# Split queries and keys laid into their rows by SBUF-to-SBUF transfers in place of a store and loads through memory

## The edit

The DRAM tensor parts_dram, its three stores, three key loads and six query loads go away. In their place twelve transfers read PARTS and write KU or QS directly: six of keys and six of queries, each with 128 source rows of 512 bytes laid into 16 rows of 8 x 512 bytes. They are issued part by part: three key and three query transfers when part 0 is written, two and two when part 1 is, one and one when part 2 is. The waits for the readers of KU and QS of earlier blocks now stand ahead of the first of them. ScalarE writes part 0 of the next block when these transfers have landed, where it waited for the stores before.

```diff
--- before.py
+++ after.py
@@ -237,7 +237,6 @@
         TURN = [MI, OB, AB[0], AB[1]]
         XB, HB, YB = [MI, OB], [AB[0], AB[1], AB[2], CS[0]], [CS[1], CS[2]]
 
-        parts_dram = nc.dram_tensor("parts_dram", [BUFS, 2, 3, P, T], BF16, kind="Internal").ap()
         max_dram = nc.dram_tensor("max_dram", [BUFS, 64, T], BF16, kind="Internal").ap()
         xs0 = nc.dram_tensor("xs0", [NEXP * REGION, D], F32, kind="Internal").ap()
         ys0 = nc.dram_tensor("ys0", [TILES0 * FT, D], F32, kind="Internal").ap()
@@ -250,7 +249,7 @@
         e_qkps, e_cos, e_qkrot, e_sin, e_qk = (event("e_qkps"), event("e_cos", 2, 0), event("e_qkrot", 1, 0),
                                                event("e_sin", 2, 0), event("e_qk"))
         e_split = event("e_split", 4)
-        e_pout, e_qs, e_ku = event("e_pout", 3, by=16), event("e_qs", 6, by=16), event("e_ku", 3, by=16)
+        e_qs, e_ku = event("e_qs", NT, by=16), event("e_ku", NT, by=16)
         e_km = event("e_km", 2, 4)
         e_vps, e_v = event("e_vps"), event("e_v")
         e_amm, e_amax = event("e_amm", *AUNITS), event("e_amax", *AUNITS)
@@ -460,26 +459,19 @@
                         keep_x(i - 2)
                     if s1:
                         b, o = i + 2, (ph + 2) % 3
-                        wait(sp, e_split, L, b)
-                        wait(sp, e_qs, L, b - 3)
-                        wait(sp, e_ku, L, b - 3, own=w_sp)
-                        for part in range(3):
-                            sp.dma_start(parts_dram[o, :, part].rearrange("q p t -> p q t"),
-                                         PARTS[:, part, :].rearrange("p (q t) -> p q t", q=2)
-                                         ).then_inc(e_pout.sem, 16)
-                        wait(sp, e_pout, L, b, own=w_sp)
-
-                        wait(sp, e_km, L, b - 1, own=w_sp)
-                        for t0, n in ((0, 3), (3, 2), (5, 1)):
-                            src = parts_dram[o, 1, TERMS_K[t0]:TERMS_K[t0] + n]
-                            sp.dma_start(KU[PAIR * t0:PAIR * (t0 + n), :, :].rearrange("p c t -> p (c t)"),
-                                         src.rearrange("a (r c) t -> (a r) (c t)", c=NC8)).then_inc(e_ku.sem, 16)
                         wait(sp, e_cmm, L, b - 3)
                         wait(sp, e_amm, L, b - 3, own=w_sp)
-                        for t in range(NT):
-                            sp.dma_start(QS[PAIR * t:PAIR * (t + 1), o, :, :].rearrange("p c t -> p (c t)"),
-                                         parts_dram[o, 0, TERMS_Q[t]].rearrange("(r c) t -> r (c t)", c=NC8)
-                                         ).then_inc(e_qs.sem, 16)
+                        wait(sp, e_km, L, b - 1, own=w_sp)
+                        for part in range(3):
+                            wait(sp, e_split, L, b, (1, 3, 4)[part])
+                            for t in range(NT):
+                                if TERMS_K[t] == part:
+                                    sp.dma_start(KU[PAIR * t:PAIR * (t + 1), :, :].rearrange("p c t -> p (c t)"),
+                                                 PARTS[:, part, T:2 * T]).then_inc(e_ku.sem, 16)
+                            for t in range(NT):
+                                if TERMS_Q[t] == part:
+                                    sp.dma_start(QS[PAIR * t:PAIR * (t + 1), o, :, :].rearrange("p c t -> p (c t)"),
+                                                 PARTS[:, part, 0:T]).then_inc(e_qs.sem, 16)
 
                 def load_gb(b):
 
@@ -667,7 +659,8 @@
                     if s1 and s == 4 - L:
 
                         wait(act, e_qk, L, i + 2)
-                        wait(act, e_pout, L, i + 1)
+                        wait(act, e_qs, L, i + 1)
+                        wait(act, e_ku, L, i + 1)
                         nc.scalar.activation(PARTS[:, 0, :], QK[:, :], ACT.Copy).then_inc(e_split.sem, 1)
                     if s == 1 and L == 1 and (not isinstance(i, int) or i + 3 < NB):
                         weigh(i + 3)
```

## The computation

```python
# layer 0 attention                                # layer 1 attention
q = apply_rope(x @ Wq.T + bq) * scale              q, k = query @ Wq.T * hd**-0.5, query @ Wk.T
k = apply_rope(x @ Wk.T + bk)                      w = softmax(q @ k.T)          # 2 maps a head
attn = softmax(where(mask, -1e5, q @ k.T))         attn = rmsnorm((w0 - lam * w1) @ v) * subln_w
x = x + ga * (attn @ v) @ Wo.T                     x = x + ga * attn @ Wo.T
x = x + gb * moe_top2(norm(x))                     x = x + gb * moe_top1(norm(x))
```

## The kernel as it stood

| what | before |
|---|---|
| median of 3 runs | 2488.13 us (2488.03 to 2491.45) |
| profiled execution: time, span | 2482.36 us, 2480.4 us |
| TensorE matmul busy | 1943.3 us (78%) |
| VectorE busy | 1708.2 us (69%) |
| ScalarE busy | 1356.6 us (55%) |
| GpSimd busy | 1328.3 us (54%) |
| hardware DMA queue | 157680 packets, 165.87 MB, 23.8% of 16 engines' span |
| chain that ended last | PE 36%, DVE 18%, DMA 14%, issue 12%, ACT 7%, SPq 7%, POOL 6% |

### Profiler output for the unedited kernel

How to read it: one execution, slowest core, us unless ns; L and a number is a source line. 1 busy time by engine, 2 the same in 40 slices (tenths; PEclk the granted TensorE clock), 3 DMA queues, 4 the chain that set the end, 5 groups by cost and what they waited for, 6 DMA issues and landing times.

```text
span 2480.4 us, 52415 instructions
## 1 busy us (share of the span) xinstructions
PE 1943.3 (78%) x16390; PEld 1247.7 (50%) x16391; DVE 1708.2 (69%) x4514; ACT 1356.6 (55%) x2969; POOL 1328.3 (54%) x1808
## 2 busy tenths in 40 slices
PE   3678778787877569996588888888888888888453
PEld 1455555555555359996244444444444444444232
DVE  3567777777777432221689999889999999997222
ACT  1245554455555334443377777777777777776311
POOL 1145555555555521112247777777767777665645
PEclk6799998889999879998599999999999999999766
DMA  6122322222222123442222222222222222221143
GB/s 188 50 75 67 84 83 65 81 70 84 66 83 80 48 92 123 121 127 76 51 56 75 80 71 69 74 76 79 68 69 78 75 79 64 60 70 44 49 146 115
DMA packets 172250, 199.26 MB, mean 80 GB/s; under 512 B 32158, under 2 KB 135918, under 8 KB 172016
## 3 DMA queue, kind: packets, MB, share of 16 engines
q1 hardware_dynamic: 157680, 165.87, 23.8%
q0 software_dynamic: 14336, 30.50, 4.0%
HBM read 120.11 MB, written 79.27 MB: 80 GB/s over the span
## 4 chain that ended last, share of the span: by engine, by line
PE 36%; DVE 18%; DMA 14%; issue 12%; ACT 7%; SPq 7%; POOL 6%; ACTq 0%; POOLq 0%; DVEq 0%
DVE MX L1345 8%; PE CS L838 5%; PE OB L855 5%; PE CS L1027 5%; PE AB L816 5%; PE AB L1015 4%; DMA max_dram<-MTS 3%; DMA QS<-max_dram 3%; SPq L480 3%; DMA parts_dram<-PARTS 3%; ACT PT L702 3%; DMA QS<-parts_dram 2%; PE AB L820 2%; SPq L475 2%; POOL QK L1638 2%
## 5 line engine op out<-in xcount | busy, mean ns | idle before, releaser
L1345 DVE TENSOR_REDUCE MX<-AB 128x2 f32<-128x512 f32 (+1 forms) x1408 | 925.5, 680 | 193.2 <-PE AB L816 90.9
L702 ACT ACTIVATE PT<-CS 128x512 f32<-128x512 f32 x1408 | 761.4, 603 | 175.1 <-PE CS L838 146.5
L838 PE MATMUL CS<-QS,KM 128*128 128x256 bf16 (+1 forms) x3072 | 528.9, 266 | 9.6 <-DMA QS<-max_dram 3.7
L816 PE MATMUL AB<-KM,QS 96*128 96x512 bf16 x1024 | 385.3, 393 | 52.6 <-DVE MX L1345 19.6
L855 PE MATMUL OB<-PT,VB 128*32 128x256 f32 (+1 forms) x6144 | 387.3, 369 | 0.0
L838 PEld LDWEIGHTS CS<-QS,KM 128*128 128x128 bf16 x3072 | 275.7, 100 | 176.3 <-ACT PT L702 45.1
L855 PEld LDWEIGHTS OB<-PT,VB 128*32 128x32 f32 x6144 | 165.7, 109 | 147.4 <-issue 68.7
L816 PEld LDWEIGHTS AB<-KM,QS 96*128 96x128 bf16 x1024 | 99.5, 97 | 188.6 <-DVE MX L1345 97.8
L1703 POOL DMA_INDIRECT xs<-H,SIDX x128 | 136.0, 1062 | 76.5 <-DVE SIDX L1438 43.2
L1648 POOL TENSOR_TENSOR RMS<-RMS,NHALF 128x32 f32<-128x32 f32 x32 | 174.5, 5452 | 2.7
L1505 DVE TENSOR_TENSOR OT<-CS,KM 128x256 f32<-128x256 f32 x71 | 30.1, 425 | 206.4 <-PE CS L1027 206.4
(11 more groups left out here) (265 smaller groups left out, 3655.6 us busy)
## 6 DMA issues: line engine op xcount, KB each, us to landing
parts_dram<-PARTS SPq DMA_DIRECT2D x192, 128.0 KB
QS<-parts_dram SPq DMA_DIRECT2D x384, 64.0 KB
MB<-mod_dram SPq DMA_DIRECT2D x64, 320.0 KB, 3.4
xs<-KM SPq DMA_DIRECT2D x32, 385.0 KB, 3.3
KU<-parts_dram SPq DMA_DIRECT2D x64, 192.0 KB
KM<-xs SPq DMA_DIRECT2D x71, 128.0 KB, 2.2
ys<-OT SPq DMA_DIRECT2D x71, 128.0 KB, 1.7
KU<-parts_dram SPq DMA_DIRECT2D x64, 128.0 KB
```

What stands on the lines that cost most here:

```text
L702: nc.scalar.activation(PT[:, (2 * G + kb) % 4, g0 * w:g1 * w], CS[n % 3][:, :], ACT.Exp).then_inc(e_exp.sem, 1)
L816: mm(bank[:, :].rearrange("p (j t) -> p j t", j=2), QS[0:ROWS, o, c, q * P:q * P + P], KM[0:ROWS, o, j:j + 2, c, :], start=True, stop=True ...
L838: x = mm(CS[n % 3][:, g * w:g * w + w], KM[:, o, j, c, kb * P:kb * P + P], QS[:, o, c, T - w:T], start=(g == 0), stop=bool(L), skip_group_ ...
L1345: v.tensor_reduce(dst, src, AX.X, ALU.max).then_inc(e_amax.sem, 1)
```

## Forecast, written ahead of the run

The prediction took the way from the third split part to its readers to set layer 0's step ends. Gains of 31, 9 and 5 us sum to 45, less 9 for the maxima: 2,452 us from 2,488.1, range 2,424 to 2,480.

## Timing with the edit

The edit saved 1.4% of the run time.

| | before | changed |
|---|---|---|
| median | 2489.79 us (2488.03 to 2493.52, 4 runs) | 2454.93 us (2451.37 to 2460.67, 4 runs) |
| ratio to before | 1 | 0.986, 95% interval 0.9833 to 0.9887 |
| profiled execution, span | 2480.4 us | 2458.6 us |

A forecast was written before the change was run, and what follows sets the result against it.

The forecast's parts named there:

- The query rows would stop setting the start of a step: Layer 0, before the maxima matmuls: TensorE's 73.0 us idle for query rows, 2.3 us per block, was taken to set step ends.
- Behind the third part the two last transfers would take 3 us: One key and one query transfer left: two issues of 0.4 us, landing 2.1 us; 6 us of the way go.
- Each of 31 steps would start 1 us earlier: Layer 0 steps: the step shown would start 0.48 us earlier, others up to their whole wait; 31 us in all.
- The first blocks of the two layers would save 9 us: First block of either layer, with nothing else to hide behind, saves about 4.5 us; 9 us for both.
- The later waits for key rows would give 5 us: VectorE's few later waits for key rows fall away nearly whole: 5 us of 32.0 counted.
- The row maxima as the next wait in line would take 9 us back: Row maxima's chain through memory, taken as unchanged, lands little ahead of its reader: 9 us taken off the sum.
- The price of the other side: Slow SBUF pieces land 9 to 10 us behind the third part: 0.5 us lost per 64 steps, 2,520 us; slower: chance 0.08.

The follow-up runs named there:

- a second comparison: The changed kernel run once more, unedited, against the kernel before: 2451.72 us beside 2497.74 us, ratio 0.9817.

## Afterwards

### Why the forecast time held and its sum did not

The main cause of the gain is that two waits near the start of each step of layer 0 became shorter together, and that TensorE's clock then fell less often. The maxima matmuls make the scores whose row maxima are taken. One wait is that of the first of them for the query rows, the other that of a later pair of these matmuls for the row maxima. Times of a step are counted here from the end of the third split part, the last of the three bfloat16 parts of a block's queries and keys to be written. Before, the first maxima matmul started 9.28 us behind it, and the row maxima, whose store stood behind the query loads in SyncE's queue, landed 11.24 us behind it. In the changed kernel these are 8.96 and 10.33 us. Each alone is worth little: with the early query rows but the maxima put back to 11.16 us, by two spare stores, the kernel took 0.997 of the time before (0.9948 to 0.9992); with the queries as late as before but the maxima at 9.60 us, moved inside SBUF, 0.9976 (0.9951 to 1.0001). Both together gave 0.986 (0.9833 to 0.9887) and, in a second comparison, 0.9817 (0.9786 to 0.9848). In the traces layer 0 took 744.4 us before, 746.2 and 746.8 us with one of the two, and 724.7 and 715.4 us with both.

The joint gain has two parts, and the larger is TensorE's clock. In 26 steps of layer 0, from the fifth to the thirtieth, two executions of the changed kernel took 17.0 and 26.1 us less than before. TensorE was idle 7.5 and 8.0 us less, and with the same 4602 matmuls it was busy 9.4 and 18.0 us less, as it stood at 1.2 GHz for 66 and 48 us and not for 89. The sizes go together: work at half rate loses half of the time spent there, so by estimate 23 and 41 us less of it are worth at most 11 and 20 us. With the early query rows alone its idle time stayed (0.4 us more), as the wait passed from the query rows to the maxima, and it stood at 1.2 GHz for 91 us. With the early maxima alone it was idle 3.5 us less but busy 4.2 us more, with 102 us at 1.2 GHz. These are one or two executions each; the clock granted over the whole kernel, in the mean of all executions, goes the same way: 0.918 to 0.919 before, 0.920 and 0.917 with one of the two, 0.927 and 0.931 with both. Steps with at most 0.5 us at 1.2 GHz took 22.6 and 22.2 us on average in the two traces of the changed kernel, the others 23.6 us; there were 4 steps of the first kind before, 7 and 12 after.

That the longer idle time is what makes the clock fall was seen only as a pattern over eight traces; no run changed the clock by itself. The extremes fit: with the transfers issued late every step starts after 3.4 us of idle time on average and none keeps the full clock, and with half of the transfers left out, and 1.4 us at most, 15 of 26 steps spend no more than 0.5 us at 1.2 GHz. The idle time ahead of the first matmul alone does not order the traces, though: with the spare stores it was 1.4 us as well, and the granted clock 0.93 as before. Why one step with 1.4 us of idle time keeps it and the next does not stays open. The Trainium skill, in "TensorE: Matmul & The Clock Gate", section "HAM oscillation — how this bites in real kernels", describes waits for DMA after which the array starts each time at half rate. By that rule a shorter wait can pay twice, and the traces agree at the two ends, at 0.88 granted clock for the longest waits and 0.97 for the shortest.

Point by point:

- **The query rows would stop setting the start of a step.** Right. TensorE's idle time that ended with them fell from 73.0 to 7.3 us in layer 0. Most of it only changed its name: all idle time before these matmuls fell from 78.2 to 67.9 us, as they now wait for the masks (VectorE's copies of the keys with a mask for each head, which the same matmuls read).
- **Behind the third part the two last transfers would take 3 us.** Wrong. The query rows landed 7.3 us behind it on average. The issue of one such transfer takes 0.60 us on SyncE, where the load of the same 64 KB from memory took 0.42 us, and the twelve start only 2.5 us ahead of the part's end, so that the last issue ends 5.4 us behind it. With half of the transfers left out the rows did land at 3.7 us. In a typical step the error cost little, since the masks end at 8.8 us in either case; in the first steps it cost more, as the point on the first blocks tells.
- **Each of 31 steps would start 1 us earlier.** This is the step that failed: 0.32 and 0.29 us were measured. The single step read beforehand was close, with 0.48 us from the end of the masks to the matmul; the mean idle time of 2.3 us was then taken as nearly half removable, although most of it passes before the masks are done. The steps did become 0.65 and 1.0 us shorter, but by the maxima and the clock.
- **The first blocks of the two layers would save 9 us.** Wrong for the first matmul: 0.8 us in layer 0 and 0.5 us in layer 1, since the masks of the first block still end 7.8 us behind its third part in layer 0, and the matmul needs them too. With half of the transfers left out the masks ended at 4.4 us and the matmul of the first block of layer 0 started 4.6 us behind its third part, where it started at 8.8 us before: it is the number of transfers that kept this saving away. Layer 1 gained in its first two steps, where the masks wait for keys, and that is counted in the next point.
- **The later waits for key rows would give 5 us.** Right in size: layer 1 up to its fourth step became 4.7 us shorter, and VectorE's wait for keys fell from 32.0 to 26.8 us.
- **The row maxima as the next wait in line would take 9 us back.** Wrong in sign. These 9 us stood on no row; the trip was taken as unchanged because no line of it is touched. But the query loads were issued ahead of it in the same queue and were on their way beside it, and both ended: the store is issued at 6.7 us and not 7.3 us, and the load follows it 1.6 to 1.8 us later and not 2.1 us. Issuing the store from ScalarE's queue alone did not bring this: issued at 6.74 us among the query loads, its load followed only 2.44 us later, and the time stayed the same (ratio 0.9994, 0.9974 to 1.0014). Whether the traffic beside it or the other queue made the trip longer was not separated. The Trainium skill, in "DMA: Bandwidth & Descriptors", section "Issuing engines are not separate DMA queues", says that transfers of all issuing engines interleave on the same 16 DMA engines; this run agrees in that another queue did not get the store past the loads.
- **The clock.** It was in no term of the sum, and it made 9.4 of 17.0 us and 18.0 of 26.1 us of what steps 5 to 30 of layer 0 gained.
- **The price of the other side.** Late transfers were priced at 0.5 us for each of 64 steps, 2520 us. With all twelve issued behind the third part the query rows landed at 10.0 us, close to that case, and the kernel took 2573.4 us: layer 0's steps grew by 2.5 us against the kernel before, because the keys were late as well (9.4 us) and held up the masks, and the clock fell in each step.

So the forecast time, 2452 us, held by luck, because errors met: a start term three times too large and first blocks too large stood against a maxima term of the wrong sign and a clock term that was missing. Leaving out memory was not the gain in itself. The kernel that issues all twelve transfers behind the third part leaves it out as well and is 3.5% slower than the kernel before.

### What to carry to other kernels

A queue that issues in order joins transfers that have nothing to do with each other: before pricing a change to some of them, list what stands behind them in the queue and beside them in flight, and ask who waits for that. Idle time that ends with a transfer can be won only down to the next condition of the same instruction, so read that one's time for a typical step and use the difference, not the idle total. Where TensorE waits several times in a step and its granted clock lies between the two levels, single fixes can give little and the last of them much, as here. Split the stretch before and after into TensorE's busy and idle time: busy time that shrinks with the same matmuls is the clock's share.

### What was not expected of the hardware

The issue of a transfer on SyncE's queue followed neither its bytes nor its pieces, and was longest from SBUF to SBUF. The lines give the shortest, median and longest issue in ns. A load of 64 KB from memory, 16 rows of 4 KB, took 0.42 us, and a store of 128 KB, 256 pieces of 512 bytes, 0.47 us:

```profile
L480 SPq DMA_DIRECT2D QS<-parts_dram x384: 302/420/1699, 60.4 to 2249.2; - x192
L467 SPq DMA_DIRECT2D parts_dram<-PARTS x192: 359/470/657, 56.2 to 2243.6; - x192
```

In the changed kernel 64 KB inside SBUF, 128 pieces of 512 bytes, took 0.60 us:

```profile
L473 SPq DMA_DIRECT2D QS<-PARTS x384: 547/599/1825, 55.6 to 2227.9; - x192
```

And the 16 KB of row maxima, 32 pieces of 512 bytes, took 0.64 us where they were moved inside SBUF:

```profile
L441 SPq DMA_DIRECT2D QS<-MTS x32: 637/642/814, 83.8 to 827.7; - x32
```

Whether it is the two ends in SBUF or the laying of many rows into few that costs the time, no run separates.

The transfers themselves were not slow: the last query rows landed 1.8 us after the end of their issue, on average over the steps 5 to 30 of layer 0, and twelve of them, 768 KB, fitted under the masks in these steps.
